# Replacing a fully written-out layer program by a loop of 16-turn passes on all five engines

## The chip, the cores and the metric

The kernel runs on one core of one Trainium2 chip. A core has five engines, each with an instruction stream of its own: TensorE (PE, matmuls; PEld is its weight load), VectorE (DVE), ScalarE (ACT), GpSimd (POOL) and SyncE (SP), which here issues the DMA transfers. They meet through semaphores. The metric is the device time of one execution in microseconds (us), median of the runs; lower is better. The profile is of one execution.

## The reference

The input is 4 sequences of 1024 positions with 128 features. It passes through an attention layer with a relative bias, and then through six layers of local attention and a gated feed-forward. Cut to what matters:

```
x = x + layernorm(attention(layernorm(x)))          # 16 heads of 8, causal, relative bias
y = layernorm(x)
for i in range(6):                                   # the "layers"
    t = shift_tokens(y)
    q, k, v = split(t @ Wqkv[i])                     # 16 heads of 64
    q = rotary(l2norm(q) * q_scale); k = rotary(l2norm(k) * k_scale)
    y = local_attention(q, k, v, window=32) @ Wo[i] + y     # own window and the one before
    h = layernorm(shift_tokens(y)) * g + b
    a, gate = split(h @ W1[i] + b1[i])
    y = (a * gelu(gate)) @ W2[i] + b2[i] + y
x = x + layernorm(y)
```

## The kernel before

The program is a row of stages: first projections, first attention, its output, the six layers, and the last output. The diff is in the stage of the six layers, the function `layers`. Its work is cut into tiles of 128 positions: 32 tiles a layer, `TILES` = 192 in all. Each tile goes through a pipeline that is 7 turns deep (`DEEPEST` = 7): in turn g the engines work on tile g (transpose of x), g-2 and g-3 (projections to q, k, v, and the rotary products), g-4 (scores), g-5 (softmax times values, output projection), g-6 and g-7 (feed-forward, which is done for two tiles at once, on odd turns).

Each of the five engines has a function `body(t)` in which its work of one turn is written in a fixed order; `t.back(lag)` yields the tile of that lag. Nothing else sets the order: no scheduler stands behind it. Every wait is written as `e.wait_ge(semaphore, value)` with a value that follows from the number of the tile.

`straight` calls `body` 199 times (192 tiles and 7 turns to drain), so that each engine's stream holds all turns one after the other, and each tile number, semaphore value and address is a constant in an instruction. `rounds`, which the other stages use, writes out the first `ring` turns, then a loop (`Fori`) of `unit` turns a pass, then the rest. In the loop the tile number is a register, so that each value and address that depends on it is worked out by register instructions ("single" ones, and "fused" ones that do several steps), on the same engine's sequencer. The first attention runs that way, four heads a pass.

Lines that the prediction speaks of, all inside `layers`: 1364 transpose of x; 1375 the projection, in six pieces c of 512 columns; 1383 and 1390 transposes of q and k; 1410 scores; 1418 transposes of the probabilities; 1433 values (its waits are lines 1423 to 1425); 1438, 1439 and 1441 the output projection, its two waits and its eight matmuls; 1459 and 1469 the feed-forward on TensorE. On VectorE 1089 is the rotary product, 1118 the sum of exponentials, 1153 the gate's product, and 118 the first step of the layer norm. On ScalarE 1233 is the square of q and k, 1300 the gelu, with a table load ahead of it. On GpSimd 1032 scales q and k, 1001 copies x.

Of the kernel before, what the change touches and what calls it, by code (L numbers as in the profile page):

```python
# [16 lines left out]
TB = S // P  # L17
# [19 lines left out]
TILES = DEPTH * NT  # L37
# [4 lines left out]
DEEPEST = 7  # L42
# [36 lines left out]
def rounds(e, body, count, ring, deepest, unit=None):  # L79

    unit = unit or ring
    whole = (count - ring) // unit
    for g in range(ring):
        body(Turn(g, g, count, ring))
    with e.Fori(0, whole) as turn:  # L85
        for place in range(unit):
            body(Turn(turn * unit + (ring + place), place % ring, count, ring))
    for g in range(ring + whole * unit, count + deepest):
        body(Turn(g, g % ring, count, ring))


def straight(e, body, count, ring, deepest):

    for g in range(count + deepest):
        body(Turn(g, g % ring, count, ring))


# [96 lines left out]
def first_projections(nc, a, X, V, ident, qt_d, kt_d, rel_d, skew):  # L194

    STEPS = NT // G
    with Part(nc, "pr") as t:
# [33 lines left out]
        def _(e):  # L231
# [16 lines left out]
            def body(t):  # L248
                for i, m in t.back(2):
# [5 lines left out]
                    for p in range(PARTS):  # L255
                        e.dma_start(qt_d[:, p, :, cols].rearrange("a p c -> p a c"), q3[:]).then_inc(q_out.sem, 16)
            rounds(e, body, STEPS, 2, 2)
            e.wait_ge(s_sk, 16 * 2 * TB)
            e.wait_ge(q_out.sem, q_out.v(STEPS - 1))
# [591 lines left out]
def layers(nc, a, X, ident):  # L851

    with Part(nc, "la") as t:
# [48 lines left out]
        def layer(n):  # L902
            return n // NT
# [17 lines left out]
        @block.sync  # L921
        def _(e):
            for mark in vs_in + ys_in:
                mark.open(e)
            for dst, src in ((lng, "lngT"), (lnb, "lnbT"), (b1, "b1T"), (mask32, "c_mask"), (rot, "c_rot")):
                e.dma_start(dst[:], a[src]).then_inc(s_in, 16)
            e.dma_start(sq[:, 0, 0:P], a["c_ident"]).then_inc(s_in, 16)
            e.dma_start(scales[:], a["scales"].partition_broadcast(P)).then_inc(s_in, 16)
            e.dma_start(b2[:], a["L0_ffn_b2"].partition_broadcast(P)).then_inc(s_in, 16)

            def load(l, q):

                to, part = ds(l % 2, 1), ds(q, 1)
                e.dma_start(Wqkv[:, to, ds(q * QKV_Q, QKV_Q)].rearrange("p l n -> p (l n)"),
                            a["wqkv"][ds(l, 1), :, ds(q * QKV_Q, QKV_Q)].rearrange("l p n -> p (l n)"))\
                    .then_inc(w_qkv.sem, 16)
                e.dma_start(Wo[:, to, ds(q * 2, 2), :].rearrange("p l c d -> p (l c) d"),
                            a["wo"][ds(l, 1), ds(q * 2, 2)].rearrange("l c p d -> p (l c) d")).then_inc(w_o.sem, 16)
                e.dma_start(W2[:, to, part, :].rearrange("p l c d -> p (l c d)"),
                            a["w2"][ds(l, 1), part].rearrange("l c p d -> p (l c d)")).then_inc(w_2.sem, 16)  # L940
            for q in range(LOADS):
                load(0, q)

            def next_layer(n, m):

                if m == 0:
                    e.wait_ge(f_mm.sem, f_mm.v(n // NT * (NT // 2) - 1))
                    load(n // NT + 1, n // TB % B)

            def w1_in(n, m):  # L950

                if m == 0:
                    e.wait_ge(g_mm.sem, g_mm.v(n // 2 - 1))
                    e.dma_start(W1[:], a["L0_ffn_W1"][ds(layer(n), 1)].rearrange("l p n -> p (l n)"))\
                        .then_inc(w_1.sem, 16)

            def v_shifted(n, m):
                u, prev = m % 2, (m - 1) % RING_V
                e.wait_ge(v_ev.sem, v_ev.v(n))
                e.wait_ge(pv_mm.sem, pv_mm.v(n - 2))  # L960
                e.dma_start(vs[WIN:P, u, :], v[0:P - WIN, m % RING_V, :]).then_inc(vs_in[u].sem, 16)
                e.dma_start(vs[0:WIN, u, :], v[P - WIN:P, prev, :]).then_inc(vs_in[u].sem, 16)

            def y_shifted(n, m):
                e.wait_ge(y_ev.sem, y_ev.v(n))
                e.dma_start(Y[1:P, m, D:2 * D], Y[0:P - 1, m, 2 * D:3 * D]).then_inc(ys_in[m % 2].sem, 16)
                e.dma_start(Y[0:1, m + 1, D:2 * D], Y[P - 1:P, m, 2 * D:3 * D]).then_inc(ys_in[m % 2].sem, 16)

            def body(t):
                for n, m in t.back(0):  # L970
                    v_shifted(n, m)
                for n, m in t.back(1):
                    y_shifted(n, m)
                for n, m in t.back(2):
                    w1_in(n, m)
                for n, m in t.back(3):
                    next_layer(n, m)
            straight(e, body, TILES, TB, DEEPEST)
            for mark in (w_qkv, w_o, w_2):
                e.wait_ge(mark.sem, mark.v(DEPTH))  # L980

        @block.gpsimd
        def _(e):
# [51 lines left out]
            def carried(n, m):  # L1035

                if m == RING_V:
                    e.wait_ge(Tk_ev.sem, Tk_ev.v(n - 1))
                    e.wait_ge(S_mm.sem, S_mm.v(n - RING_V))
                    end = kT[:, :, RING_V * P:RING_V * P + WIN]  # L1040
                    e.tensor_tensor(kT[:, :, 0:WIN], end, unit[:].unsqueeze(2).to_broadcast([P, H // 2, WIN]),
                                    ALU.mult).then_inc(kc_ev.sem, 1)
# [10 lines left out]
            def body(t):  # L1053
# [13 lines left out]
                    x_copied(n, m)  # L1067
                for n, m in t.back(4):
                    carried(n, m)
            straight(e, body, TILES, TB, DEEPEST)  # L1070

        @block.vector
        def _(e):
# [42 lines left out]
            def summed(n, m, h):  # L1116
                e.wait_ge(ex_ev.sem, ex_ev.v(n, h + 1))
                e.tensor_reduce(rs[:, h, :], windows(h), AX.X, ALU.add).then_inc(c_sum.sem, 1)  # L1118
# [44 lines left out]
            def body(t):  # L1163
# [45 lines left out]
                        gated(n, m, 2)  # L1209
                for n, m in t.back(4):  # L1210
                    summed(n, m, 1)
            straight(e, body, TILES, TB, DEEPEST)

        @block.scalar
        def _(e):
# [80 lines left out]
            def gelu(n, m, j):  # L1296
                (c, w), pair = PIECES[j], n // 2
                e.wait_ge(g_mm.sem, g_mm.v(pair, j + 1))
                e.wait_ge(a_ev.sem, a_ev.v(pair - 1, j + 1))
                e.activation(gl[0:w, j, :], ps[0:w, BANK_F, 0:2 * P], ACT.Gelu,  # L1300
                             bias=b1[0:w, 3 + j, ds(layer(n), 1)]).then_inc(g_ev.sem, 1)

            def body(t):
# [45 lines left out]
                for n, m in t.back(6):  # L1349
                    if m % 2:  # L1350
                        gelu(n, m, 1)
            straight(e, body, TILES, TB, DEEPEST)

        @block.tensor
        def _(e):
# [37 lines left out]
            def masked(n, m, h):  # L1393

                e.wait_ge(nm_ev.sem, nm_ev.v(n - 1, h + 1))
                e.matmul(ps[:, BANK_S + h, :], identb[:], over(mask[:, min(m, 1), :], 4), start=True, stop=True)
# [76 lines left out]
            def body(t):  # L1473
# [75 lines left out]
                        hidden(n, m, 2)  # L1549
                for n, m in t.back(3):  # L1550
                    masked(n, m, 0)
            straight(e, body, TILES, TB, DEEPEST)


def last_output(nc, X, x2_d, out):
# [130 lines left out]
```

## Time and profile before

| what | value |
|---|---|
| median of 3 runs | 4383.18 us (4380.54 to 4383.54) |
| the profiled execution | 4380.54 us, its span 4378.7 us |
| mean granted TensorE clock | 0.969 |
| layer part, about 1050 to 4320 us | PE busy 3241 us, DVE 2788, ACT 2837, POOL 2265 of 3270 us |
| instructions in the profile | 124836 |
| instruction blocks read by DMA, whole span | q8 316 (5.18 MB), q14 176 (1.44 MB) |

A busy share is an average over stages. PE busy time counts matmuls whose ends are modelled and that overlap, so it is read by stretch and beside the other engines. "idle before" of a row is time in which that engine had nothing to do ahead of the row, with what ended it; "issue" means that no semaphore of another engine ended it. A row whose engine ends in q (PEldq, DVEq) is of the sequencer: waits and register instructions. They are not counted as busy.

### The profile page before, as it was taken

The page shows a single profiled execution, that of the slowest core. Times are in us where ns is not written, and L with a number is a line of the kernel's source. Part 1 is how long each engine was busy: PE and PEld are TensorE (multiplying, and loading weights), DVE is VectorE, ACT ScalarE, POOL GpSimd, SP SyncE. Part 2 cuts the span into 40 slices and gives each one's busy share as a digit, 9 for nine tenths or more (in the row PEclk, how much of TensorE's full clock was granted, in tenths as well). Part 3 has the DMA queues.
Part 4 walks back from the last instruction along what each step waited for, and adds up shares of the span by engine and source line. Part 5 has one row for each costly group of instructions (what it writes and reads, how often), then busy time and mean ns, then how long its engine had stood idle before and what let it go on. Part 6 is the DMA issues. An engine that isn't in the chain of part 4 may idle for free. (4 is left out here: it accounts for less than half of the span.)

```text
span 4378.7 us, 124836 instructions
## 1 busy us (share of the span) xinstructions
PE 4132.4 (94%) x44000; PEld 2958.4 (68%) x44000; DVE 3601.4 (82%) x8420; ACT 3593.7 (82%) x6842; POOL 2336.7 (53%) x2840
## 2 busy tenths in 40 slices
PE   4799999975999999999999999999999999999993
PEld 2466666653777777777777777777777777777773
DVE  6588888876888888888888888888888888888884
ACT  1799989952888888888888888888888888888882
POOL 1000000005776767676677676767776777667761
PEclk7899999986999999999999999999999999999996
DMA  6777777731111111111111111111111111111111
GB/s 226 220 224 236 230 223 237 224 116 65 46 41 46 36 43 41 46 41 46 33 46 41 46 41 41 38 46 41 46 36 43 41 46 41 42 37 46 41 46 45
DMA packets 258632, 358.17 MB, mean 82 GB/s; under 512 B 44404, under 2 KB 216156, under 8 KB 257884
## 3 DMA queue, kind: packets, MB, share of 16 engines
q1 hardware_dynamic: 258140, 351.55, 26.7%
q8 instruction: 316, 5.18, 0.5%
q14 instruction: 176, 1.44, 0.1%
HBM read 151.19 MB, written 93.34 MB: 56 GB/s over the span
## 5 line engine op out<-in xcount | busy, mean ns | idle before, releaser
L1375 PE MATMUL la_ps<-la_Wqkv,la_xsT 128*128 128x512 f32 x2304 | 1191.1, 612 | 2.9 <-DVE la_rsk L1089 1.6
L1032 POOL TENSOR_TENSOR la_rt<-la_rt,la_rn 128x1024 f32<-128x1024 f32 x384 | 722.9, 1904 | 27.5
L1089 DVE TENSOR_TENSOR la_rsq<-la_ps,la_tab 128x1024 f32<-128x1024 f32 x384 | 469.2, 1222 | 93.5 <-ACT la_sq L1233 91.3
L1096 DVE TENSOR_REDUCE la_ssum<-la_sq 128x8 f32<-128x512 f32 x768 | 502.4, 674 | 0.0
L1410 PEld LDWEIGHTS la_ps<-la_kT,la_qB 128*64 128x64 f32 x12288 | 390.5, 138 | 145.8 <-issue 145.8
L1233 ACT ACTIVATE la_sq<-la_ps 128x512 f32<-128x512 f32 x768 | 448.8, 597 | 43.6 <-PE la_ps L1375 30.2
L1375 PEld LDWEIGHTS la_ps<-la_Wqkv,la_xsT 128*128 128x128 f32 x2304 | 377.4, 190 | 141.3 <-issue 94.0
L1089 DVE TENSOR_TENSOR la_rsk<-la_ps,la_tab 128x1024 f32<-128x1024 f32 x384 | 466.1, 1214 | 6.1 <-ACT la_sq L1233 3.9
L1441 PEld LDWEIGHTS la_ps<-la_Wo,la_oT 128*128 128x128 f32 x3072 | 366.7, 192 | 110.2 <-issue 103.4
L481 POOL COPY at_vh<-V 128x64 f32 (+1 forms) x64 | 15.2, 238 | 786.2 <-PE at_ps L680 785.4
L1410 PE MATMUL la_ps<-la_kT,la_qB 128*64 128x64 f32 x12288 | 433.2, 224 | 0.0
L130 POOL TENSOR_TENSOR la_ln_stats<-la_ln_stats,la_ln_power 128x1 f32<-128x1 f32 x192 | 105.7, 551 | 595.7 <-DVE la_ln_stats L125 595.7
L1433 PEld LDWEIGHTS la_ps<-la_pB,la_vs 128*64 128x64 f32 x6144 | 311.6, 138 | 147.2 <-ACT la_pB L1277 76.0
L1433 PE MATMUL la_ps<-la_pB,la_vs 128*64 128x64 f32 x6144 | 389.0, 225 | 2.3 <-ACT la_pB L1277 2.3
L585 ACT ACTIVATE at_probs<-at_ps,at_mn 128x128 f32<-128x128 f32 (+7 forms) x512 | 369.2, 742 | 22.6 <-DVE at_mn L510 21.5
L1441 PE MATMUL la_ps<-la_Wo,la_oT 128*128 128x128 f32 x3072 | 383.0, 278 | 2.3 <-ACT la_oT L1282 1.8
L1433 PE MATMUL la_ps<-la_pB,la_v 128*64 128x64 f32 x6144 | 379.8, 222 | 0.0
L1015 POOL TENSOR_TENSOR la_rt<-la_rsk 128x512 f32<-128x512 f32 x192 | 243.6, 1269 | 251.7 <-PE la_ps L1390 168.8
L1118 DVE TENSOR_REDUCE la_rs<-la_ps 128x8 f32<-128x512 f32 x384 | 264.5, 689 | 121.9 <-ACT la_ps L1270 121.1
L1255 ACT ACTIVATE la_qB<-la_ps 64x512 f32<-64x512 f32 x384 | 225.9, 588 | 153.7 <-PE la_ps L1383 151.3
L665 PEld LDWEIGHTS at_ps<-ident,at_probs 128*128 128x128 f32 x2304 | 271.8, 146 | 117.2 <-ACT at_pT L592 55.1
L665 PE MATMUL at_ps<-ident,at_probs 128*128 128x128 f32 x2304 | 349.1, 278 | 0.4 <-ACT at_pT L592 0.4
(168 smaller groups left out, 10204.4 us busy)
## 6 DMA issues: line engine op xcount, KB each, us to landing
at_band<-skew_scratch SPq DMA_DIRECT2D x64, 1536.0 KB, 7.3
la_vs<-la_v SPq DMA_DIRECT2D x192, 384.0 KB, 3.6
skew_scratch<-at_R SPq DMA_DIRECT2D x64, 1024.0 KB, 6.7
la_vs<-la_v SPq DMA_DIRECT2D x192, 128.0 KB, 3.4
la_Wqkv<-in_wqkv SPq DMA_DIRECT2D x28, 384.0 KB, 3.7
kt_scratch<-pr_k SPq DMA_DIRECT2D x24, 384.0 KB, 3.2
qt_scratch<-pr_q SPq DMA_DIRECT2D x24, 384.0 KB, 4.1
at_qh<-qt_scratch SPq DMA_DIRECT2D x64, 144.0 KB
```

Source lines behind the costliest of these rows:

```text
L585: e.activation(probs[u][:, m % 2, i % G, 0:w], logits(i)[:, 0:w], ACT.Exp, bias=mn[:, i:i + 1], scale=-1.0).then_inc(p_ev.sem, 1)
L665: mm = e.transpose(ps[:, T_BANKS[jj % 2], i % G * P:(i % G + 1) * P], probs[u][:, m % 2, i % G, j * P:(j + 1) * P], ident[:])
L1015: e.tensor_tensor(dst[:, :, 0, :], c[:, :, 0, :], s[:, :, 1, :], ALU.add)
L1032: e.tensor_tensor(heads(rt, w), heads(rt, w), wide(rn[:, w * H:(w + 1) * H], D), ALU.mult)\
L1089: e.tensor_tensor(dst.rearrange("p f (h d) -> p f h d", d=D), ps[:, c % 2, :].rearrange("p (h d) -> p h d", d=D).unsqueeze(1).to_broadcast ...
L1096: e.tensor_reduce(ssum[:, c * 8:(c + 1) * 8], sq[:, c % 2, :].rearrange("p (h d) -> p h d", d=D), AX.X, ALU.add).then_inc(ss_ev.sem, 1)
L1118: e.tensor_reduce(rs[:, h, :], windows(h), AX.X, ALU.add).then_inc(c_sum.sem, 1)
L1233: e.activation(sq[:, c % 2, :], ps[:, c % 2, :], ACT.Square).then_inc(sq_ev.sem, 1)
L1375: e.matmul(ps[:, c % 2, :], xsT[:, m * P:(m + 1) * P], Wqkv[:, ds(layer(n) % 2, 1), c * 512:(c + 1) * 512], start=True, stop=True)\
L1410: mm = e.matmul(bank[g * D:(g + 1) * D, col:col + D], qB[:, 4 * h + j, w, :, :], kT[:, 4 * h + j, at:at + 2 * WIN], start=False, stop=True ...
L1433: mm = e.matmul(to[:, :, g, :], keys[:, head:head + D], pB[:, pair, 2 * g + par, :, :], start=True, stop=True, skip_group_check=True)
L1441: mm = e.matmul(ps[:, BANK_Y, 0:E], oT[:, j, :], Wo[:, ds(layer(n) % 2, 1), j, :], start=(j == 0), stop=(j == 7))
```

## The change

The five calls of `straight` become calls of `rounds` with `ring` 8 and `unit` 16, and `straight` goes. With 192 tiles that makes 8 turns written out, a loop of (192 - 8) // 16 = 11 passes of 16 turns (turns 8 to 183), and 15 turns written out behind it. The branch back is taken ten times.

```diff
@@ -89,12 +89,6 @@
-def straight(e, body, count, ring, deepest):
-
-    for g in range(count + deepest):
-        body(Turn(g, g % ring, count, ring))
-
@@ -975,7 +969,7 @@  (SyncE; the same in GpSimd, VectorE, ScalarE and TensorE)
                 for n, m in t.back(3):
                     next_layer(n, m)
-            straight(e, body, TILES, TB, DEEPEST)
+            rounds(e, body, TILES, TB, DEEPEST, 2 * TB)
```

What stands in each engine's stream is the same work in the same order. In the loop's 16 tiles it has more between it: 340 fused and 109 single register instructions on TensorE, 125 and 139 on VectorE, 150 and 194 on ScalarE, 111 and 124 on GpSimd, 36 and 1 on SyncE. The body has 838 instructions on VectorE, 970 on ScalarE, 526 on GpSimd and 124 on SyncE.

In the rows below, ISA is a fused register instruction and REGISTER_ALU a single one; a wait in brackets is one that stands at or ahead of the instruction. Plain waits have no row. The line numbers of the change are 6 lower. First TensorE in an even tile, from projection c=0 to the output projection, before:

```order
L1375 MATMUL la_ps<-la_Wqkv,la_xsT 128x512 [waits la_ve,la_wq,la_xte]
L1441 MATMUL la_ps<-la_Wo,la_oT 128x128 [waits la_oe,la_ye,la_wo,la_xte,la_nte]
L1441 MATMUL la_ps<-la_Wo,la_oT 128x128 x7
L1383 MATMUL la_ps<-ident,la_rt 128x128 [waits la_sc,la_tqe,la_tke]
L1383 MATMUL la_ps<-ident,la_rt 128x128 x3
```

and in the change's loop:

```order
L1363 REGISTER_ALU
L1364 ISA [waits la_xte]
L1366 ISA [waits la_wq]
L1369 ISA [waits la_ve]
L1369 MATMUL la_ps<-la_Wqkv,la_xsT 128x512
L1433 ISA [waits la_ye,la_oe,la_xte,la_nte]
L1435 ISA [waits la_wo]
L1435 MATMUL la_ps<-la_Wo,la_oT 128x128
L1435 ISA
L1435 MATMUL la_ps<-la_Wo,la_oT 128x128
```

The matmuls are the same; the waits have moved from them to register instructions ahead, and between two matmuls of the output projection stands one more. Next VectorE in an odd turn, from the output projection's sum with x to the rotary products, before:

```order
L1132 TENSOR_TENSOR la_Y<-la_ps,X 128x2x64 [waits la_wom]
L1127 TENSOR_TENSOR la_pr<-la_ps,la_rc 128x512 [waits la_ptm,la_crc]
L1153 SCALAR_TENSOR_TENSOR la_gT<-la_ps,la_b,la_gl 128x256 [waits la_ge]
L1089 TENSOR_TENSOR la_rsq<-la_ps,la_tab 128x2x512 [waits la_ad,la_tab,la_sq]
L1089 TENSOR_TENSOR la_rsk<-la_ps,la_tab 128x2x512 [waits la_ad,la_tab,la_sq]
```

and in the change's loop:

```order
L1126 ISA [waits la_wom]
L1126 REGISTER_ALU
L1126 TENSOR_TENSOR la_Y<-la_ps,X 128x2x64
L1121 TENSOR_TENSOR la_pr<-la_ps,la_rc 128x512 [waits la_ptm,la_crc]
L1144 REGISTER_ALU
L1147 ISA [waits la_ge]
L1147 SCALAR_TENSOR_TENSOR la_gT<-la_ps,la_b,la_gl 128x256
L1080 REGISTER_ALU
L1083 TENSOR_TENSOR la_rsq<-la_ps,la_tab 128x2x512 [waits la_ad,la_tab,la_sq]
L1080 REGISTER_ALU
L1082 REGISTER_ALU [waits la_tab,la_sq]
L1083 TENSOR_TENSOR la_rsk<-la_ps,la_tab 128x2x512 [waits la_ad]
```

The wait for the gelu (la_ge) and one of those for the squares (la_sq) now stand on register instructions. Last, TensorE at the end of the loop's body, where an odd turn ends, in the change:

```order
L1451 REGISTER_ALU
L1453 MATMUL la_ps<-la_ynT,la_W 85x256 [waits la_ae]
L1453 MATMUL la_ps<-la_ynT,la_W 85x256
L1390 MATMUL la_ps<-la_mask,la_identb 128x512 [waits la_nm]
L85 REGISTER_ALU
L85 COMPARE_AND_BRANCH
```

After the mask's matmul the branch goes back to the body's first instruction, where before the transpose of x (line 1364) followed directly.

## Rows read from the trace of the kernel before

**Rows 1.** page, part 1: engine, busy us (share of the span), instructions

```profile
PE 4132.4 (94%) x44000; PEld 2958.4 (68%) x44000; DVE 3601.4 (82%) x8420; ACT 3593.7 (82%) x6842; POOL 2336.7 (53%) x2840
```

**Rows 2.** a stretch: us, busy of PE, PEld, DVE, ACT, POOL, PEclk, DMA

```profile
1100.00:1700.00 600.00, 599.31 (x7017) 444.23 (x7017) 516.80 (x999) 525.89 (x1016) 423.32 (x506) 1.00 0.15 43
```

**Rows 3.** waits, 2300 to 3310 us: engine, line, releaser, us, times, longest

```profile
DVE la_gT L1153 <- ACT la_gl L1300: 32.9, 30, 1.1
...
DVE la_rsq L1089 <- ACT la_sq L1233: 24.2, 30, 0.8
...
DVE la_ln_stats L118 <- issue: 12.7, 31, 1.2
...
ACT la_sq L1233 <- PE la_ps L1375: 7.8, 30, 0.3
...
PE la_ps L1383 <- POOL la_rt L1032: 1.1, 5, 0.3
```

**Rows 4.** line 1438, 1100 to 4300 us: count, ns min/median/max, first and last start

```profile
L1438 PEldq EVENT_SEMAPHORE  x190: 51/51/51, 1108.1 to 4291.1; - x190
```

**Rows 5.** line 85, the other stages' loops: queue instructions, ns min/median/max

```profile
L85 DVEq FUSED_REGOPS  x24: 63/85/92, 27.4 to 4363.7; - x24
...
L85 DVEq ALU_OP  x24: 40/40/40, 45.1 to 4372.8; - x24
L85 DVEq COMPARE_BRANCH  x24: 50/56/74, 45.2 to 4372.9; - x24
L85 PEldq FUSED_REGOPS  x21: 44/68/73, 22.0 to 1002.9; - x21
...
L85 PEldq ALU_OP  x21: 32/32/32, 40.2 to 1018.5; - x21
```

**Rows 6.** DMA queues, 210 to 910 us (attention loop): packets, MB, share

```profile
q1 hardware_dynamic: 123310, 160.41, 74.3%
```

**Rows 7.** DMA queues, 2000 to 2700 us (layer part)

```profile
q8 instruction: 67, 1.10, 0.6%
```

**Rows 8.** DMA issues, whole span: count, KB each, median us to landing

```profile
la_W<-in_w SPq DMA_DIRECT2D x28, 64.0 KB, 3.4
...
la_b<-in_b1T SPq DMA_DIRECT2D x1, 18.0 KB, 1.6
```

**Rows 9.** line 1380 on TensorE's queue, 2511 to 2512 us

```profile
L1380 PEldq EVENT_SEMAPHORE  x1: 51/51/51, 2511.4 to 2511.4; - x1
```

**Rows 10.** timeline of PE: start us, us, line, operation, count

```profile
2513.22 0.60 PE L1383 MATMUL la_ps<-ident,la_rt 128*128 128x128 f32 x4
2513.65 1.02 PE L1375 MATMUL la_ps<-la_Wqkv,la_xsT 128*128 128x512 f32 x2
```

**Rows 11.** timeline of POOL around 2514 us (idle before, releaser in brackets)

```profile
2514.58 0.55 POOL L130 TENSOR_TENSOR la_ln_stats<-la_ln_stats,la_ln_power 128x1 f32<-128x1 f32 x1 [3.56 <-DVE la_ln_stats L125]
```

**Rows 12.** timeline of DVE around 2516 us

```profile
2515.94 0.69 DVE L1118 TENSOR_REDUCE la_rs<-la_ps 128x8 f32<-128x512 f32 x1 [1.05 <-ACT la_ps L1270]
```

**Rows 13.** timeline of ACT around 2510 us

```profile
2509.99 0.47 ACT L1300 ACTIVATE la_gl<-la_ps,la_b 128x256 f32<-128x256 f32 x1
2510.50 0.60 ACT L1233 ACTIVATE la_sq<-la_ps 128x512 f32<-128x512 f32 x1
```

**Rows 14.** line 1439 on TensorE's queue, 2523 to 2525 us

```profile
L1439 PEldq EVENT_SEMAPHORE  x1: 51/51/51, 2524.0 to 2524.0; - x1
```

**Rows 15.** timeline of PEld, 2523 to 2531 us

```profile
2524.03 1.86 PEld L1441 LDWEIGHTS la_ps<-la_Wo,la_oT 128*128 128x128 f32 x16 [0.64 <-issue]
...
2529.80 0.30 PEld L1375 LDWEIGHTS la_ps<-la_Wqkv,la_xsT 128*128 128x128 f32 x2
```

**Rows 16.** timeline of DVE around 2528 us

```profile
2528.41 1.22 DVE L1089 TENSOR_TENSOR la_rsq<-la_ps,la_tab 128x1024 f32<-128x1024 f32 x1 [0.81 <-ACT la_sq L1233]
```

**Rows 17.** waits in the attention loop, 207 to 917 us

```profile
DVE at_ps L510 <- issue: 32.4, 56, 0.6
...
PEld at_ps L644 <- issue: 18.1, 52, 1.1
```

More of the change, by code:

```diff
@@ L1069, in body @@
                     carried(n, m)
-            straight(e, body, TILES, TB, DEEPEST)
+            rounds(e, body, TILES, TB, DEEPEST, 2 * TB)
         @block.vector
@@ L1211, in body @@
                     summed(n, m, 1)
-            straight(e, body, TILES, TB, DEEPEST)
+            rounds(e, body, TILES, TB, DEEPEST, 2 * TB)
         @block.scalar
@@ L1351, in body @@
                         gelu(n, m, 1)
-            straight(e, body, TILES, TB, DEEPEST)
+            rounds(e, body, TILES, TB, DEEPEST, 2 * TB)
         @block.tensor
@@ L1551, in body @@
                     masked(n, m, 0)
-            straight(e, body, TILES, TB, DEEPEST)
+            rounds(e, body, TILES, TB, DEEPEST, 2 * TB)
 def last_output(nc, X, x2_d, out):
```

## The prediction

> **What bounds the kernel now.** I read the busy table first, then the stretches of the layer part, the waits there, and last single instructions at the places where the change bites. The busy table gives TensorE 94% of the span, but that is a modelled busy time [rows 1]. The stretch from 1100 to 1700 us is the stronger view: TensorE's matmul stream is busy 599.3 of 600 us at the full granted clock (1.00, which is 2.4 GHz), while VectorE, ScalarE and GpSimd have 517, 526 and 423 us of work [rows 2]. In 60 tiles matmuls wait for GpSimd 1.1 us in all [rows 3]. So TensorE's stream sets the layer part, VectorE and ScalarE have 12 to 14% of slack, GpSimd 30%. One tile takes (4291.1 - 1108.1) / 189 = 16.84 us [rows 4]; 192 of them are three quarters of the span.
>
> The change removes no tensor work. It swaps a program written out for all 199 turns for one with 8 turns ahead, a loop of 11 passes of 16 turns, and 15 turns behind. So only what an engine's sequencer does can cost: (A) ten taken branches back on each engine, (B) register instructions in 176 of the tiles. The loop body has 449 of them on TensorE (340 fused, 109 single, some 28 a tile), 264 on VectorE, 344 on ScalarE, 235 on GpSimd and 37 on SyncE; each stretch before has none in the layer part.
>
> **A, the branches back.** The attention stage already runs in such a loop. There the branch itself takes 56 ns on VectorE [rows 5], and in 700 us of it the DMA queues carry no instructions at all: only q1 is listed [rows 6]. So a body that short is kept. In the layer part the sequencers are fed all the time: 67 blocks of 16 KB (1.10 MB) on q8 in 700 us [rows 7]. The new body is 16 tiles long, so on TensorE it is 1.10 MB x 16 x 16.84 / 700 = 0.42 MB, and I assume that its first block is gone when the branch is taken. I take q8 as TensorE's, as its bytes fit that engine's instructions. The Trainium skill ("Runtime: NRT & Kernel Launch", Instruction fetch mechanics) says that a taken branch to a target outside the two-block window has to fetch it before going on, which agrees with the silence of [rows 6] for a short body; by the page's sizes the bodies of ScalarE and VectorE would not fit either. The same skill ("Advanced Engine Details and Errata", Control Flow Timing) gives a compare-and-branch 108 ns; the row has 56 ns, the measurement decides, and ten branches are 1 us or less by either.
>
> The trace of before has no fetch after a branch. Nearest: an 18 KB load takes 1.6 us from issue to landing, a 64 KB one among the layer traffic 3.4 us [rows 8]. These bound one fetch; I take 2.0 us, near the row of its size. How much of it reaches TensorE's stream depends on what each engine has queued. The body ends on an odd tile, as at 2513 us:
> - TensorE: its sequencer is past the wait of line 1380 at 2511.4 us, while that work streams from 2513.22 [rows 9, 10]. It is 1.8 us ahead, the branch stands just ahead of this, so 2.0 us of fetch leave 0.2 to 0.4 us open.
> - GpSimd branches after its copy of x, ahead of an idle 3.56 us [rows 11]: hidden.
> - VectorE branches after line 1118, which itself waits 1.05 us for the exponentials [rows 12]; the fetch goes on under the wait and the 0.69 us of work: about 0.3 us left.
> - ScalarE has no such cover. It goes from the gelu at 2509.99 (0.47 us) to the square at 2510.50 [rows 13]. The branch is read when the gelu has started, so 2.0 - 0.5 = 1.5 us are open. The squares, the rotary products on VectorE, the next matmul of line 1375 (2513.65 [rows 10]) and the copies that follow on ScalarE all hang on it; I give them 0.5 us in hand, so 1.0 us reaches TensorE.
> With a little for VectorE that is 1.5 us a branch: **A = 10 x 1.5 = 15 us**. Low end 0 (all of it queued over); high end three engines in series with the long fetch, 3 x 3.4 = 10.2 us, 102 us. SyncE's body has 124 instructions, fewer than VectorE's in the attention loop (272), which is kept: nothing.
>
> **B, the register instructions.** One takes 68 ns fused and 32 ns single on TensorE, 85 and 40 on VectorE [rows 5]. On TensorE 340/16 x 68 + 109/16 x 32 = 1.7 us a tile, some 3 us with a gap as long again between them. TensorE's sequencer has room for that in 16.84 us; it matters only where it is not ahead of the array, or where the register instruction itself carries the wait. Reading the order against the trace, for a pair of tiles:
> - Output projection: in the even tile the wait of line 1439 is passed at 2524.0 and the weights load at 2524.03 [rows 14, 15]: nothing in hand. Two register instructions now stand behind that wait where one plain wait stood: +0.12 us. Between its eight matmuls stands one each, hidden under 0.11 us a pass.
> - Projection c=3: the rotary product ends at 2528.41 + 1.22 = 2529.63, the weights load at 2529.80 [rows 16, 15]. The wait now sits on a fused instruction: +0.09 us.
> - VectorE: the gate product now starts behind a fused instruction with the wait (0.11 us), the first rotary product behind one single and one fused (0.19 us); both stand among its idle times, 32.9 and 24.2 us in 60 tiles [rows 3]. ScalarE: the square behind one single (0.08 us; 7.8 us of idle) [rows 3]. Half of these 0.38 us reaches TensorE, as these engines have slack and the products have 0.2 to 1 us in hand.
> Sum 0.40 us a pair, 0.20 us a tile: **B = 176 x 0.20 = 35 us**. Low end 0, with all of it issued ahead. High end by the nearest rows: in the attention loop, with 106 register instructions for four heads on TensorE, the idle time put down to issue is 18.1 / 52 = 0.35 us a head at line 644 and 32.4 / 56 = 0.58 us on VectorE [rows 17]; in series 0.93 us a tile, 164 us. My value is nearer to the low row since here TensorE has twelve passes of 0.43 us a tile (1.02 us for two, the last one's drain included [rows 10]) in which its sequencer catches up.
>
> **One more edit inside B:** the table load ahead of the gelu of line 1300 did not wait for the matmul; now that wait sits on a fused instruction ahead of the load. In before the load starts after the matmul's end by about 0.2 us, so it costs nothing as long as TensorE isn't late; if it is, up to the load's length is added once a pair. I leave it in the high end of B.
>
> **Sum.** 15 + 35 = 50 us on the profiled execution's 4380.5 us: 4430.5. That run is the fastest of three; their median is 2.6 us higher, so 4433 us (+1.1%).
>
> **Rivals.**
> - *Instruction supply in series:* every engine loses its fetch at another moment and nothing covers the other. For: a tile's work goes round four engines. Against: the idle times of rows 11 and 12. A = 102, with B 35: 4520 us.
> - *Registers as in the attention loop:* the sequencers lose their lead, 0.93 us a tile. For: rows 17. Against: there no engine streams without a break as TensorE does here. 164 + 15: 4562 us.
> - *Nothing reaches TensorE:* sequencers are ahead everywhere. For: 599.3 of 600 us busy, slack on all others. A + B under 8 us: 4388 us.
> - *Faster:* VectorE idles 12.7 us in 60 tiles ahead of line 118 with "issue" as the cause [rows 3]. If that is a sequencer that waits for its instructions, and the loop body of VectorE stays on the chip, it goes: 12.7 / 60 x 176 = 37 us, less some 5 us of A: 4351 us. It decides only if the 838 instructions of that body stay resident and VectorE's idle time reaches TensorE's stream; [rows 2] speaks against the second.
> - *The loop is not what runs:* excluded by the order shown; the branch is there on all five.
>
> **How the numbers follow.** Forecast 60% (its own range 4405 to 4480: A from 5 to 35, B from 20 to 65), supply in series 15%, registers as in attention 12%, nothing 10%, faster 3%. Time 4433 us. The range has to leave out no more than 2 in 10: from 4395, above the case "nothing", to 4535, above the series case and below the attention case. This kernel's runs tell 0.2% (9 us) from no change; the case "nothing" falls within that, so faster 0.03, same 0.10, slower 0.87.
>
> **What would show it.** In the profile after: q8 carries about as many blocks as before; ten gaps in TensorE's stream 269 us apart, each 1 to 2 us, and one on ScalarE ahead of line 1227 (1233 before) of 1.5 us (A); tiles between the gaps at 17.04 us instead of 16.84 (B); idle time ahead of the output projection grown by some 0.1 us. Wrong would be: no gaps, or gaps of over 4 us; tiles over 17.4 us; or a tile as long as before.

## The result, and the profile after

The changed kernel takes 4479.7 us (median of 4 runs, 4475.1 to 4482.0), the kernel before in the same comparison 4381.9 us: +97.8 us, a ratio of 1.0225 with a 95% interval of 1.0211 to 1.0239. The forecast was 4433 us, in the range of 4395 to 4535. The sign is right and the time lies inside the range, but the loss is twice the forecast one. The experiments below show that some 35 to 40 us of it come through a wait that the forecast did not have, and most of the rest through a dearer branch on TensorE.

The page of the kernel after, the line that answers to [rows 1] (engine, busy us, share, instructions) and its instruction queues:

```profile
PE 4185.3 (93%) x44000; PEld 2964.7 (66%) x44000; DVE 3697.2 (83%) x8420; ACT 3591.3 (80%) x6842; POOL 2342.0 (52%) x2840
...
q8 instruction: 350, 5.73, 0.5%
q14 instruction: 286, 2.34, 0.2%
```

and the stretch that answers to [rows 2] (us, busy of PE, PEld, DVE, ACT, POOL, clock, DMA):

```profile
1100.00:1700.00 600.00, 590.73 (x6809) 431.58 (x6808) 518.25 (x968) 509.25 (x985) 409.20 (x489) 1.00 0.15 42
```

TensorE is busy 590.7 of 600 us where it was 599.3, at the same full clock, and gets through 6809 matmuls instead of 7017, 3% fewer. The modelled busy time hides half of the loss: over the whole program (span 4478.4 us, before 4378.7) PE has 47 us more of idle time and 53 us more of busy time for the same matmuls, while the weight loads (PEld) are busy 6 us longer and have 93 us more between them. The queue q8 carries 350 blocks instead of 316, and q14 286 instead of 176. A body that was kept would have needed far fewer than the written-out program, so the loop is fetched anew in every pass, as assumed. Of the other engines VectorE alone is busy clearly longer (3697 against 3601 us) with as many instructions: some of them have become longer.

The row that answers to [rows 4]:

```profile
L1432 PEldq EVENT_SEMAPHORE  x184: 51/51/51, 1108.1 to 4291.8; - x184
```

(4291.8 - 1108.1) / 183 = 17.40 us a tile, where it was 16.84; over 176 tiles that is 98 us, the whole difference. The waits from 2300 to 3310 us, where [rows 3] stand for before:

```profile
DVE la_gT L1147 <- ACT la_gl L1294: 40.1, 29, 1.4
...
DVE la_rsq L1083 <- ACT la_sq L1227: 26.3, 32, 2.0
ACT la_lns L1240 <- DVE la_hs L1096: 25.7, 27, 1.2
...
DVE la_ln_cell L109 <- DMA la_Y<-la_Y: 15.4, 24, 1.5
...
PEld la_ps L1358 <- issue: 8.8, 3, 3.2
PEld la_ps L1377 <- issue: 7.4, 27, 0.3
PE la_ps L1358 <- issue: 7.3, 3, 2.8
...
DVE la_ssum L1090 <- issue: 7.1, 3, 2.5
...
ACT la_sq L1227 <- issue: 6.4, 3, 2.3
```

Two names first. la_hs is VectorE's operation on the sums of squares of q and k; from it ScalarE (la_lns, la_r) and GpSimd (la_nw, la_rn) work out the norms by which GpSimd then scales la_rt, the rotated q and k. TensorE transposes la_rt after that. la_rt itself comes from four sums on GpSimd, two for q and two for k; "the second rotary sum" below is the second one for k. Two things are to be seen. First, three gaps of 2 to 3 us (three branches fall into this stretch) on each of TensorE, VectorE and ScalarE, with "issue" as the cause: term A. Second, two waits that come 27 times in some 29 pairs of tiles: ScalarE for la_hs (line 1096), and TensorE ahead of line 1377, the transposes of q, 0.27 us on average. In before the same two rows have 6 each:

```profile
ACT la_lns L1246 <- DVE la_hs L1102: 5.6, 6, 1.3
...
PEld la_ps L1383 <- issue: 2.2, 6, 0.4
```

**A branch.** Line 85 of the kernel after, 1100 to 4200 us (queue, instructions, ns min/median/max, first and last start):

```profile
L85 POOLq COMPARE_BRANCH  x11: 40/54/55, 1387.5 to 4179.3; - x11
...
L85 ACTq COMPARE_BRANCH  x11: 40/45/45, 1403.1 to 4194.7; - x11
...
L85 PEldq COMPARE_BRANCH  x11: 76/3555/4015, 1404.7 to 4196.3; - x11
L85 DVEq ALU_OP  x10: 40/40/40, 1410.8 to 3923.8; - x10
L85 DVEq COMPARE_BRANCH  x10: 63/63/74, 1410.9 to 3923.8; - x10
```

On TensorE the record of the branch itself holds the fetch: 3.56 us in the median, 76 ns the one time it is not taken. On the others the branch is short and the gap follows it. The first branch in order of time:

```profile
1405.71 1.09 ACT L1227 ACTIVATE la_sq<-la_ps 128x512 f32<-128x512 f32 x2 [2.08 <-issue]
...
1406.35 1.23 DVE L1083 TENSOR_TENSOR la_rsq<-la_ps,la_tab 128x1024 f32<-128x1024 f32 x1 [1.77 <-ACT la_sq L1227]
...
1408.62 0.14 PEld L1358 LDWEIGHTS la_ps<-ident,la_xc 128*128 128x128 f32 x1 [2.69 <-issue]
...
1414.02 0.69 DVE L1090 TENSOR_REDUCE la_ssum<-la_sq 128x8 f32<-128x512 f32 x1 [2.55 <-issue]
```

ScalarE stands idle 2.1 us, TensorE 2.7 us, and VectorE, whose branch comes 6 us later, 2.6 us. These are idle times and not the fetches themselves: VectorE's next instruction starts 3.0 us after its branch, and the branch stands behind line 1112 (1118 in before), which covers a part. TensorE's 2.7 us isn't all that its branch costs. Until 2.5 us of work further on, its delay grows to 4.1 us: the 32 weight loads of the values right behind the branch take 1.58 us in the median, elsewhere 0.88. I take it that TensorE's sequencer starts again without a lead; no run tests that. To size the two terms apart I took the start of every transpose of x (line 1358; 1364 in before) from the trace. Away from the branches a pair of tiles takes 34.36 us in the median, in before 33.62: +0.74 us a pair, 88 pairs in the loop, **B = 65 us**. Around a branch the tiles take 4.2 us more than that: **A = 42 us**. The sum is 107; the pairs of before are not all of the median length and have 9 us over it, which leaves the 98 measured.

### The profile page after: what moved, and what is told of

Same layout as the page of the kernel before. It is cut to its first block and busy times, and to the rows that moved or that the text cites. A ratio compares the mean times of both kernels' runs of the same rounds, so it can differ in the third digit from the quotient of the medians.

```text
span 4478.4 us, 137304 instructions
## 1 busy us (share of the span) xinstructions
PE 4185.3 (93%) x44000; PEld 2964.7 (66%) x44000; DVE 3697.2 (83%) x8420; ACT 3591.3 (80%) x6842; POOL 2342.0 (52%) x2840
## 5 line engine op out<-in xcount | busy, mean ns | idle before, releaser
L1369 PE MATMUL la_ps<-la_Wqkv,la_xsT 128*128 (+1 forms) x2304 | 1195.1, 614 | 6.4 <-DVE la_rsk L1083 3.5
L1083 DVE TENSOR_TENSOR la_rsq<-la_ps,la_tab 128x1024 f32<-128x1024 f32 x384 | 469.3, 1222 | 104.5 <-ACT la_sq L1227 101.4
L1369 PEld LDWEIGHTS la_ps<-la_Wqkv,la_xsT 128*128 128x128 f32 x2304 | 378.1, 191 | 150.4 <-issue 109.7
L1083 DVE TENSOR_TENSOR la_rsk<-la_ps,la_tab 128x1024 f32<-128x1024 f32 x384 | 465.1, 1211 | 4.7 <-ACT la_sq L1227 4.4
L1435 PE MATMUL la_ps<-la_Wo,la_oT 128*128 (+1 forms) x3072 | 385.1, 279 | 8.9 <-ACT la_oT L1276 1.8
L586 ACT ACTIVATE at_pT<-at_ps 128x512 f32<-128x512 f32 (+3 forms) x576 | 283.3, 514 | 66.5 <-PE at_ps L659 57.6
```

Of the source, the lines that this page charges most:

```text
L586: e.activation(dst, src, ACT.Copy).then_inc(tA.sem, 1)
L1083: e.tensor_tensor(dst.rearrange("p f (h d) -> p f h d", d=D), ps[:, c % 2, :].rearrange("p (h d) -> p h d", d=D).unsqueeze(1).to_broadcast ...
L1369: e.matmul(ps[:, c % 2, :], xsT[:, m * P:(m + 1) * P], Wqkv[:, ds(layer(n) % 2, 1), c * 512:(c + 1) * 512], start=True, stop=True)\
L1435: mm = e.matmul(ps[:, BANK_Y, 0:E], oT[:, j, :], Wo[:, ds(layer(n) % 2, 1), j, :], start=(j == 0), stop=(j == 7))
```

## The experiments

The kernel before had 4380.6, 4383.2 and 4383.7 us beside the three groups of runs, and each "+" is against its own group's. For each kernel I give, from its trace, the median pair of tiles away from branches (33.62 in before), the excess at a branch, and the number of long la_hs (over 0.6 us, of 192 in the layers: 14 in before, 86 after; the 15 and 88 of some expectations count those over 0.3 us).

After the result I had a theory of my own for these two terms: all of it is TensorE's sequencer, the fetch behind its branch and the register instructions that stand between the matmuls of the output projection. The interval from there to the next matmuls had grown by 0.4 us in the even tile. The first group was built on it.

**Only TensorE looped.** In the kernel before, one call is changed:

```diff
@@ TensorE's program
-            straight(e, body, TILES, TB, DEEPEST)
+            rounds(e, body, TILES, TB, DEEPEST, 2 * TB)
```

> Only TensorE runs the six layers as the loop of 16-turn passes; the other four engines have all 199 turns written out as before. Theory (everything that reaches the time is on TensorE's own sequencer: its fetch behind each taken branch with the issue-bound refill, and the register instructions at the output projection of the even tile): nearly the whole loss stays, about 4470 us, +85 to +95 us against before. Rival (the fetches of ScalarE, VectorE and GpSimd and their register instructions make up about half, in series with TensorE's): about 4430 us, +50.

Measured: 4436.7 us, +56, ratio 1.0129 (1.0112 to 1.0146). A pair takes 33.81 us (+0.19), a branch 4.1 us, and there are 17 long la_hs. So TensorE's own sequencer is enough for nearly all of A, 41 of 42 us, but only 17 of the 65 us of B. My theory had neither the time nor the place of B.

**All but TensorE looped.** The reverse diff: four calls are changed, TensorE's stays.

> The reverse: TensorE has all turns written out, the other four engines run the loop. Theory (TensorE's sequencer alone): the gaps behind the branches shrink to what ScalarE's fetch of 2 us leaves open, 0.5 to 1.5 us each, and tiles are as long as before: about 4395 us, +10 to +15. Rival (half of the loss is the other engines'): about 4430 us, +50. My prediction on record, in which ScalarE's and VectorE's terms made 10 + 3 of the 15 us and 17 of the 35 us, would give +30.

Measured: 4486.5 us, +106, ratio 1.0242 (1.0225 to 1.0259). That is no faster than the kernel with all five looped. A pair takes 34.28 us (+0.66), a branch 5.2 us. My theory (+10 to +15 us), its rival (+50) and the +30 us of the forecast on record all fall: TensorE has not one register instruction in its layers here, and B is nearly whole. The waits of 2300 to 3310 us in this kernel:

```profile
ACT la_lns L1246 <- DVE la_hs L1102: 28.9, 29, 1.3
...
PEld la_ps L1383 <- issue: 10.3, 26, 0.4
...
PE la_ps L1383 <- POOL la_rt L1032: 5.7, 23, 0.3
```

The last row names it: the wait "issue" ahead of the transposes of q is one for GpSimd's la_rt. It was not the eight matmuls of the output projection that took longer, it was what follows them.

**Longer passes.** `unit` is 32 and 64 turns instead of 16, on all five engines.

> Passes of 32 turns in place of 16 on all five engines: 5 passes, 4 taken branches, 160 tiles in the loop. The register instructions of a tile stay about the same. Theory (4.3 us a branch and 0.31 us a tile): 4 x 4.3 + 160 x 0.31 = 17 + 50 = +67 us, about 4449. Rival (the loss at the branch is mostly a price of the longer supply of instructions in the loop, not of the taken branch): +90 or more.

Measured: 4457.0 us, +76, ratio 1.0178 (1.0161 to 1.0195): 34.35 us a pair, 4.6 us a branch, four of them. By its own count 80 pairs x 0.73 + 18 = 77 us; I had expected +67. A goes with the number of branches; B with the pairs in the loop.

> Passes of 64 turns: 2 passes, 1 taken branch, 128 tiles in the loop. As 64 is two layers, the parity of the layer is a constant in the body: no register instruction stands between the eight matmuls of the output projection any more, and TensorE has 11.8 register instructions a tile instead of 28. Theory (only those that stand where TensorE's sequencer has no lead cost anything, and most of that is the ones between the matmuls): 4 us for the branch and 128 tiles x 0.08 = 10, +14 us, about 4396. Rival (register instructions cost by their number wherever they stand): 4 + 128 x 0.31 x 11.8 / 28 = +21 us, about 4403; and if the loss were the loop's form itself, 128 x 0.31 + 4 = +44 us.

Measured: 4427.2 us, +47, ratio 1.0108 (1.0091 to 1.0125), the value that I had given for "the loop's form itself". A pair still takes 34.27 us in the median, with less than half as many register instructions on TensorE: 64 pairs x 0.65 + 5 = 47.

**What is behind B: the long la_hs.** Up to here I had followed TensorE. The medians of every instruction's start in a pair, before and after, show more. The delay starts in the odd turn: ScalarE's table load ahead of the gelu is 0.12 us late (its wait stands on a fused instruction), the gate's product on VectorE another 0.16 us (the same), then the output projection's sum with x by 0.3 us against the next pair, and SyncE's shift of it, on which the layer norm of the next turn waits. In the next even turn la_hs arrives 0.37 us late. The kernel before, timeline from 2520 us (start, duration, engine, line, [idle before]):

```profile
2519.67 1.28 POOL L1015 TENSOR_TENSOR la_rt<-la_rsk 128x512 f32<-128x512 f32 x1 [2.08 <-PE la_ps L1390]
2520.56 0.41 DVE L1160 TENSOR_TENSOR X<-la_ps,la_yb 128x256 f32<-128x256 f32 x1
2520.89 0.17 DVE L1102 TENSOR_SCALAR la_hs<-la_ssum 128x32 f32<-128x32 f32 x1
2520.91 1.29 POOL L1016 TENSOR_TENSOR la_rt<-la_rsk 128x512 f32<-128x512 f32 x1
```

and the kernel after, the same place at 2602 us:

```profile
2602.61 0.41 DVE L1154 TENSOR_TENSOR X<-la_ps,la_yb 128x256 f32 x1
2602.81 1.28 POOL L1010 TENSOR_TENSOR la_rt<-la_rsk 128x512 f32<-128x512 f32 x1
2602.94 1.19 DVE L1096 TENSOR_SCALAR la_hs<-la_ssum 128x32 f32<-128x32 f32 x1
2604.05 1.28 DVE L1103 TENSOR_REDUCE la_rmax<-la_ps 128x8 f32<-128x512 f32 x2
2604.17 0.23 ACT L1240 ACTIVATE la_lns<-la_hs 128x32 f32<-128x32 f32 x1 [0.93 <-DVE la_hs L1096]
2604.43 0.23 ACT L1242 ACTIVATE la_r<-la_lns 128x32 f32<-128x32 f32 x1
2604.73 0.24 POOL L1015 TENSOR_TENSOR la_nw<-la_r 128x32 f32<-128x32 f32 x1 [0.64 <-ACT la_r L1242]
...
2606.11 3.77 POOL L1026 TENSOR_TENSOR la_rt<-la_rt,la_rn 128x1024 f32<-128x1024 f32 x2
2608.13 0.42 PEld L1377 LDWEIGHTS la_ps<-ident,la_rt 128*128 128x128 f32 x4 [0.29 <-issue]
```

In before la_hs begins 20 ns ahead of GpSimd's second rotary sum here (7 ns in the median of the odd tiles) and takes 0.17 us. In the loop it begins 0.13 us behind it and takes 1.19 us: it ends at 2604.13, that sum at 2604.09. In all fourteen traces every la_hs of over 0.3 us ends 34 to 46 ns after one of the two sums for k. The switch is sharp: of the odd tiles' la_hs in these traces, 520 take under 0.2 us and none of them began more than 28 ns behind the second sum, while all 609 that began 32 ns or more behind it ended only with that sum. Behind the long la_hs ScalarE's two steps, GpSimd's four and the scaling of q are 0.9 us late, and TensorE's weights for the transposes of q, which in before loaded right behind the output projection, now wait for the scaling of q, the first half of the two at line 1026 (2606.11 + 1.9 = 2608.0; loaded at 2608.13). The Trainium skill ("SBUF — State Buffer", Who interferes with whom) says that a `tensor_scalar` between SBUF tiles can enter a mode that needs the port pair shared with GpSimd, and that the later of the two then blocks until the first ends. These rows agree with it: 1.19 us instead of 0.17. That it is this port pair, and not something else that the two engines share, no run here shows; that it is the order of the two starts, the counts above do. Two further kinds of run test the consequence.

**la_hs moved.** One swap in VectorE's turn, made in the change (`hs_first`) and in the kernel before (`before_hs_first`):

```diff
+                for n, m in t.back(3):
+                    clipped(n, m)
                 for n, m in t.back(7):
                     if m % 2:
                         next_x(n, m)
-                for n, m in t.back(3):
-                    clipped(n, m)
```

> The change's kernel with one swap on VectorE: in a turn, la_hs (line 1096 of the change, a 128x32 operation) now stands ahead of the sum to X (line 1154) instead of behind it. New theory: the loop makes VectorE about 0.3 us late once a pair (table load and gelu, gate's product), so that la_hs comes after GpSimd's second rotary sum has begun; it then ends only with that one (1.18 us in 88 of 96 odd tiles, where it was 0.17 us in all but 15 before), GpSimd's chain behind it is 0.9 us late and TensorE waits 0.6 us at the transposes of q. With the swap la_hs starts about 0.4 us earlier, ahead of that sum: the long la_hs go down to under 20, and B falls from some 55 to some 15 us: about 4438 us, +55 to +60 against before. Rival (TensorE's register instructions at the output projection make the 0.6 us; the long la_hs only goes with it): about 4478, no gain.

Measured: 4445.8 us, +63, ratio 1.0143 (1.0126 to 1.0160), so 34 us less than the change. 7 long ones are left, a pair takes 33.90 us. Its timeline at 2623 us:

```profile
2623.18 1.26 POOL L1009 TENSOR_TENSOR la_rt<-la_rsk 128x512 f32<-128x512 f32 x1 [1.83 <-DVE la_rsk L1083]
2624.32 0.18 DVE L1096 TENSOR_SCALAR la_hs<-la_ssum 128x32 f32<-128x32 f32 x1
2624.40 1.28 POOL L1010 TENSOR_TENSOR la_rt<-la_rsk 128x512 f32<-128x512 f32 x1
2624.59 0.42 DVE L1154 TENSOR_TENSOR X<-la_ps,la_yb 128x256 f32 x1
```

la_hs is back ahead of the second sum and short; the 7 long ones met the first sum for k. Everything ahead of it is as late as in the change (the layer norm's first step at 1.17 us into the pair, 0.70 in before). That splits the 0.74 us of B: 0.46 go with the long la_hs, 0.28 do not.

> The same swap in the kernel before, where 15 of the 96 la_hs are long and their pairs of tiles take 34.07 us instead of 33.61. Theory: these go, 15 x 0.46 = 7 us: about 4375 us, the rest as before. If the later sum to X costs something of its own: 4380 to 4385. Rival (the order on VectorE matters in itself, not the moment against GpSimd): as much gain or loss here as in the looped kernel.

Measured: 4376.9 us against 4383.2, ratio 0.9984 (0.9975 to 0.9994): faster by 6 us. No long one is left, though 70 take about 0.3 us, since they meet the end of the first sum for k; that costs nothing that the time shows. The swap gives 6 us where 14 were long and 34 us where 86 were, so it isn't the order as such.

**A delay without a loop.** If that is the way, VectorE being late must be enough. The first try:

```diff
                     if m % 2:
                         gated(n, m, 0)
+                        for k in range(5):
+                            e.memset(pad[:, k, :], 0.0)
```

> The kernel before, nothing looped, no register instructions; behind the first gate's product of each pair (line 1153, j = 0) VectorE has five memsets of 128x2 elements more, of some 60 ns each: 96 x 0.3 = 29 us of work on an engine that has 80 us of idle in 600. Theory: the 0.3 us of delay alone brings the long la_hs: 70 or more of 96 instead of 15, pairs of 34.2 us, some +40 to +50 us, about 4425. Rival (the register instructions on TensorE are what costs): hidden, 4380 to 4385.

Measured: 4384.8 us, ratio 1.0006 (0.9996 to 1.0015), 13 long ones. It tells nothing: the trace has the five memsets started 10 ns apart, and the rotary product behind them comes only 0.02 us later than before. There was no delay to speak of. The second try puts a real one ahead of the first gate's product (`before_late`), and the same with the swap (`before_late_hs`):

```diff
                     e.wait_ge(f_mm.sem, f_mm.v(pair - 1))
+                    e.scalar_tensor_tensor(pad[0:w, :], ps[0:w, BANK_F, 2 * P:3 * P], b1[0:w, j, ds(layer(n), 1)],
+                                           gl[0:w, j, 0:P], ALU.add, ALU.mult)
```

> The kernel before, nothing looped; the five memsets of the earlier run overlapped and delayed the work behind them by 0.02 us only, so here a real delay: ahead of the first gate's product of each pair stands a copy of half of it (128 of 256 columns, into a scratch tile), about 0.25 us of VectorE's time by the 0.49 us that the whole one takes; 96 x 0.25 = 24 us on an engine with 14% of idle. Theory: la_hs comes after GpSimd's second rotary sum has begun: 70 or more long ones instead of 15, pairs of 34.1 to 34.3 us, 4420 to 4435 us (+40 to +50). Rival (VectorE's slack takes 0.25 us, and what the loop costs is in its register instructions): 4380 to 4386.

Measured: 4405.4 us, +22, ratio 1.0052 (1.0034 to 1.0070), 68 long ones; a pair with one takes 33.96 us, one without 33.62.

> The same extra 0.25 us, with la_hs ahead of the sum to X. Theory: the delay is now harmless, since la_hs keeps its place ahead of GpSimd's second sum: under 20 ones of over 1 us, 4377 to 4390 us. Rival (the delay reaches TensorE by another way, through the rotary products or the projections): as slow as without the swap.

Measured: 4376.6 us, ratio 0.9987 (0.9977 to 0.9997), no long one, 33.61 us a pair. The four kernels without a loop stand so:

| | la_hs behind the sum to X | la_hs ahead of it |
|---|---|---|
| as before | 4383 us, 14 long | 4377 us, 0 long |
| VectorE 0.25 us late once a pair | 4405 us, 68 long | 4377 us, 0 long |

The delay costs 22 us with the old order and nothing with the new one. This shows the long la_hs to be what turns a delay of VectorE into time, with no register instruction anywhere in the layers. By la_hs only 0.06 us of the delay are left, and they suffice. I had expected twice the amount: a long one costs 0.34 us a pair here against the 0.46 us of the change.

**One engine at a time.** VectorE alone and ScalarE alone looped, the rest as before:

> Only VectorE runs the layers as the loop. Its part of the 0.3 us is the fused instruction ahead of the gate's product, 0.16 us by the medians. Theory: that is half of the delay; if the threshold lies below it, the long la_hs come and B is 40 us or more, if not, under 10 us. The ten branches: VectorE's fetch of 3 us, of which TensorE sees 1 to 3 us: 10 to 30 us. Together 4395 to 4455; a B that lies between (some pairs long, some not) would show that the threshold is at about this delay. Rival (B is TensorE's own): B 0, time 4390 to 4410.

Measured: 4455.6 us, +72, ratio 1.0167 (1.0151 to 1.0184): 34.19 us a pair (+0.57), 3.1 us a branch, 86 long ones.

> Only ScalarE runs the layers as the loop; its part of the delay is the wait that now stands on a fused instruction ahead of the table load (0.12 us by the medians of the kernel with four looped engines). VectorE alone brought 86 long la_hs and +72 us. Theory: 0.1 us may or may not pass the threshold (la_hs starts 0.01 us ahead of GpSimd's second sum in before): 20 to 90 long la_hs, B between 5 and 45 us, and 10 x 1 to 2 us for ScalarE's fetch of 2.4 us: 4395 to 4440 us, the count of long la_hs going with B at about 0.6 us each. Rival (B goes with VectorE's register instructions by themselves): no long la_hs more than the 15, B 0, 4393 to 4403 us.

Measured: 4430.3 us, +47, ratio 1.0103 (1.0085 to 1.0121): 33.96 us a pair (+0.34), 2.15 us a branch, 88 long ones. So either engine's 0.1 to 0.2 us is enough by itself, as it must be where some 35 ns decide. VectorE's +0.57 is more than its long la_hs: by the medians of TensorE's starts 0.42 us of it arise at the transposes of q, in ScalarE's kernel 0.31. At the branch the two add up, 3.1 + 2.15 = 5.2 us, what the four engines cost together; with TensorE's own 4.1 us they don't: 4.2 for all five. ScalarE's gap ends while TensorE's branch still waits. VectorE's comes 6 us later, at the place where it costs TensorE 1.7 us when VectorE is looped alone, and in the change it costs nothing there. By what way a TensorE that is already 4 us late takes it up wasn't tested.

**Both remedies in the loop.** Passes of 64 turns and the swap:

> The loop at its best by what the runs have shown: passes of 64 turns (one taken branch, no register instructions between the matmuls of the output projection) and la_hs ahead of the sum to X. Theory: 4377 us (the straight kernel with the swap) + 5 us for the one branch + 64 pairs x 0.0 to 0.1 us = 4382 to 4388, the same as before within what can be told, with TensorE's register instructions 11.8 a tile and those of the other engines as in the change. Rival (the loop has a price per tile of its own that the swap does not touch, as the 0.29 us a pair that is left in the looped kernel with the swap): 4377 + 5 + 64 x 0.29 = 4400.

Measured: 4397.9 us, +14, ratio 1.0030 (1.0017 to 1.0043): 33.86 us a pair, 5.2 us for the one branch, one long la_hs. 64 x 0.24 + 5 = 20, less the 6 us that the swap gives, is 14. The rival of the expectation holds: some 0.25 us a pair stay that neither remedy touches. By the medians most of it stands in two places of TensorE's odd turn, +0.08 us at the transposes behind that of x and +0.12 us at the projection's sixth piece (c=5), which waits for VectorE's la_rsk: from 2300 to 3310 us "PEld L1369 <- DVE la_rsk L1083" comes 35 times with 8.0 us, in before 3 times with 0.7. The last 0.05 us come at the third piece (c=2), where a wait for la_rsq has become a row of its own. That VectorE's rotary products are late there is read from the trace and wasn't tested. GpSimd and SyncE were never looped alone either.

Per engine looped, together:

| looped | measured, us | us a branch | us a pair | long la_hs |
|---|---|---|---|---|
| none (before) | 0 | - | 33.62 | 14 |
| TensorE | +56 | 4.1 | +0.19 | 17 |
| ScalarE | +47 | 2.15 | +0.34 | 88 |
| VectorE | +72 | 3.1 | +0.57 | 86 |
| all but TensorE | +106 | 5.2 | +0.66 | 89 |
| all five (the change) | +98 | 4.2 | +0.74 | 86 |
| all five, la_hs ahead | +63 | 5.0 | +0.28 | 7 |

## Why the prediction was right or wrong

- **What bounds the kernel:** right. TensorE's stream had no slack, and its weight loads, as busy as before within 6 us, have 93 us more between them of the 98 us of the result.
- **A, the body is fetched anew on the long engines and kept on SyncE:** right. Before has 316 blocks on q8 and 176 on q14. TensorE looped alone has 351 and 177, so q8 is TensorE's, as taken; ScalarE or VectorE alone has 316 and 211. SyncE goes on 0.3 us after its branch; with passes of 64 turns, a body four times as long, it takes 2.7 us.
- **A, the price of a fetch:** wrong by nearly a factor of two. 2.0 us was taken from the DMA row of an 18 KB load [rows 8]; TensorE's took 3.56 us in the median, just above the 3.4 us that I had as the high end, and VectorE and ScalarE stood idle 2.3 to 2.6 and 2.0 to 2.3 us behind theirs. The 56 ns of [rows 5] are the length of a record and not what a branch takes either: in the attention loop VectorE's next instruction starts 0.32 us after a taken branch and 0.10 us after one not taken, so the row does not speak against the 108 ns that the prediction quotes.
- **A, who pays:** wrong. I gave TensorE 0.2 to 0.4 us of the 1.5 and ScalarE 1.0. TensorE alone brings 4.1 of the 4.2 us: a longer fetch, a lead of 0.9 us where I had 1.8 (3.56 less the 2.7 us that it stood), and some 1.4 us more behind the branch, a term that the sum didn't have. VectorE's fetch, which I took as hidden but for 0.3 us, costs 3.1 us when it is alone. The place was right, behind line 1118, but the branch is read only when that line's wait is over and it has started (1410.78 us, the branch at 1410.87), so the fetch can't go on under the wait; the 0.69 us of work is all its cover. A came to 42 us instead of 15.
- **A, supply in series** (the rival, 102 us): not what happens with TensorE in the loop, 4.2 against 4.1 + 5.2. Among ScalarE and VectorE it is, 5.2 = 3.1 + 2.15.
- **B, TensorE's part:** right in size, one of its two places with luck. Forecast 0.12 + 0.09 = 0.21 us a pair, measured 0.19 with TensorE alone. By the medians 0.12 of it come at the output projection of the even tile, as forecast; c=3 adds nothing, and 0.07 come at c=5 of the odd turn. The matmuls between which register instructions stand are no slower.
- **B, VectorE's and ScalarE's part:** this is the step that failed. I had counted the delays (0.38 us a pair) and let half of them reach TensorE, as if a delay were passed on in proportion. It isn't: 0.1 us makes la_hs begin behind GpSimd's sum and adds 1.0 us to it. Measured 0.66 us a pair with four engines looped, where the sum had 0.19; 0.41 of the 0.66 arise at the transposes of q, behind the long la_hs. The rows for it were to be had in the trace of before: a `la_hs` of 0.17 us beside 14 of 1.18, and 6 of 30 waits of ScalarE for it.
- **The table load ahead of the gelu, priced at nothing:** wrong. Its 0.12 us are the first part of the delay, and ScalarE alone brings +0.34 us a pair; the table load wasn't tested apart from ScalarE's other register instructions.
- **The rival "faster":** it took the 12.7 us ahead of line 118 [rows 3] for a sequencer that waits for its instructions. In the kernel after the wait at this place has the name that it lacked, DMA la_Y<-la_Y, SyncE's shift. It grew to 15.4 us; nothing was gained there.
- **The rival "registers as in attention"** (164 us): B is 65; the lead of the sequencers was not lost.
- **The total:** 50 us forecast, 98 measured, the terms short by 27 and 30 us. That the time lies inside the stated range is in part luck: the forecast's own case ended at 4480 us with A up to 35 and B up to 65, and A came to 42. The range went on to 4535 only for the rival of supply in series, which isn't what happened. The signs to watch for came out as follows. Ten gaps in TensorE's stream: there, 2.7 us the first and with what follows 4.2 us a branch instead of 1 to 2, at the 4 us that I had named as wrong. ScalarE's ahead of line 1227: 2.1 us instead of 1.5. Tiles of 17.04 us: 17.18.

## What to carry to other kernels

Look for the short instruction whose duration has two values in the trace, since it can show a contest that is decided by a few ns and turns a small delay on either engine into a large one; then move it to where it is not contested before changing anything else. A delay put on an engine with 14% of idle need not vanish in its slack: follow it along its own order to the next place where it meets another engine. The price of a loop is to be counted by engine, and the fetches behind taken branches of different engines need not add up: writing out one engine alone may give nothing.

Of the kernels tried, the one without a loop and with la_hs ahead of the sum to X beats both, by 0.16% against before.

## What the runs showed of the hardware

- At a taken branch back over a body that is not kept, TensorE's branch lasts 3.56 us in the median (3.3 to 4.0), and VectorE and ScalarE stand idle 2.3 to 2.6 and 2.0 to 2.3 us in the change. SyncE with a body of 124 instructions goes on after 0.3 us, with one four times as long after 2.7 us.
- Behind such a branch TensorE's next 32 weight loads take 1.58 us instead of 0.88.
- VectorE's 128x32 `tensor_scalar` between SBUF tiles takes 0.17 to 0.18 us, or 1.18 us when GpSimd's 128x512 sum began well before it: short in 520 cases that began at most 28 ns behind the sum, held up to the sum's end in all 609 that began 32 ns or more behind. Each one of over 0.3 us ended 34 to 46 ns after GpSimd's instruction.
- The reciprocal (0.19 us) and the sum of squares (0.67 us) kept their length beside the same instructions of GpSimd.
- Memsets of 128x2 that the profile shows with 59 ns each start 10 ns apart, so that five delay nothing by a measurable amount.
